# Step in which the low part of the third query group's weights is made: 6 in place of 8

## The edit

The entry `("q", 2)` moves from the list of step 8 to the end of the list of step 6. VectorE's subtraction for the low part of query group 2 is then its third one in step 6, and step 8 keeps one. The order of all subtractions over the kernel, the order of the high parts and the semaphore counts stay the same; so does every other instruction.

```diff
-SPLIT_AT = {5: [("q", 0)], 6: [("q", 1), ("kv", 0)], 8: [("q", 2), ("kv", 1)], 9: [("q", 3), ("kv", 2)], 10: [("kv", 3)],
+SPLIT_AT = {5: [("q", 0)], 6: [("q", 1), ("kv", 0), ("q", 2)], 8: [("kv", 1)], 9: [("q", 3), ("kv", 2)], 10: [("kv", 3)],
             11: [("o", 2)], 12: [("o", 3)], 13: [("o", 0)], 14: [("o", 1)]}
```

## What the kernel has to compute

```python
def xattn(x, ctx):                                   # x, ctx: (16, 64, 256)
    q = rope(rms_norm((x @ wq).reshape(B, 64, 16, 128), q_norm_w))
    k = rope(rms_norm((x @ wk).reshape(B, 64, 4, 128), k_norm_w))
    k_ctx = rms_norm((ctx @ wk_ctx).reshape(B, 64, 4, 128), k_norm_w)
    k_full, v_full = concat([k_ctx, k]), concat([ctx @ wv_ctx, x @ wv])
    probs = softmax(q @ k_full.T / sqrt(128) + causal_mask)
    return (probs @ v_full) @ wo

x = x + tanh(g_xattn) * xattn(layernorm(x), ctx)
x = x + tanh(g_ffn) * ffn(layernorm(x))              # silu(x Wg) * (x Wu), then Wd; weights rounded to fp8
```

## Where the time went without the edit

| | |
|---|---|
| median of 3 runs | 306.92 us (306.76 to 307.05) |
| profiled execution | 306.83 us, its span 305.0 us |
| PE (TensorE matmul) busy | 292.4 us, 96% |
| DVE (VectorE) busy | 230.3 us, 76% |
| ACT (ScalarE) busy | 235.0 us, 77% |
| POOL (GpSimd) busy | 183.5 us, 60% |
| chain that ended last | PE 70%, DVE 12%, ACT 6%, issue 4%, POOL 3%, DMA 2% |
| granted TensorE clock | 1.0 of full speed |

### One profiled run, no edit

How to read it: one execution, slowest core, us unless ns; L and a number is a source line. 1 busy time by engine, 2 the same in 40 slices (tenths; PEclk the granted TensorE clock), 3 DMA queues, 4 the chain that set the end, 5 groups by cost and what they waited for, 6 DMA issues and landing times.

```text
span 305.0 us, 6572 instructions
## 1 busy us (share of the span) xinstructions
PE 292.4 (96%) x2203; PEld 233.7 (77%) x2203; DVE 230.3 (76%) x497; ACT 235.0 (77%) x898; POOL 183.5 (60%) x181
## 2 busy tenths in 40 slices
PE   8898999999999999999999999999999999998976
PEld 3354666667787888888888888888888888886865
DVE  1669998889899967889975876777775865786553
ACT  2586789977888788898988778868888788877622
POOL 1446685668748696447945687457845686555230
PEclk9999999999999999999999999999999999999999
DMA  6999100000000010000000010000000000000001
GB/s 200 381 391 398 42 17 2 0 1 20 2 2 1 2 34 2 0 2 26 13 0 2 0 38 1 2 0 20 1 2 0 3 18 2 0 2 17 3 0 38
DMA packets 6722, 12.86 MB, mean 42 GB/s; under 512 B 800, under 2 KB 4256, under 8 KB 6688
## 3 DMA queue, kind: packets, MB, share of 16 engines
q1 hardware_dynamic: 6688, 12.43, 11.5%
HBM read 11.38 MB, written 1.05 MB: 41 GB/s over the span
## 4 chain that ended last, share of the span: by engine, by line
PE 70%; DVE 12%; ACT 6%; issue 4%; POOL 3%; DMA 2%; SPq 1%; DVEq 0%; POOLq 0%
PE ps_scores L714 8%; PE ps_attn L762 7%; PE ps_q L416 6%; PE ps_transposed L439 6%; PE ps_kv L416 6%; PE ps_y L460 6%; PE ps_ff L568 5%; PE ps_probs L439 5%; PE ps_y L453 4%; PE ps_q L421 3%; PE ps_ff L590 3%; PE ps_y L469 3%; PE ps_kv L421 3%; PE ps_kv L427 2%; DMA q_raw<-in_wq_dram 2%
## 5 line engine op out<-in xcount | busy, mean ns | idle before, releaser
L970 ACT ACTIVATE probs<-ps_scores,exp_bias,q_scale 128x128 f32<-128x128 f32 x128 | 57.0, 460 | 9.6 <-DVE exp_bias L1276 9.6
L1458 POOL TENSOR_TENSOR q_rot<-q_rot,q_sin 128x512 f32<-128x512 f32 x31 | 40.2, 1296 | 30.6 <-DVE q_sin L1139 30.6
L1538 POOL TENSOR_TENSOR probs<-probs,row_inv 128x512 f32<-128x512 f32 x32 | 36.5, 1139 | 18.9 <-DVE row_inv L1363 18.9
L1436 POOL TENSOR_TENSOR q_scale<-ssq_eps,minus_half 128x4 f32<-128x4 f32 x32 | 36.8, 1151 | 12.8 <-DVE ssq_eps L1326 11.7
L795 ACT ACTIVATE squares<-ps_q 128x128 bf16<-128x128 f32 x128 | 34.0, 288 | 8.9 <-DVE q_sin L1139 5.2
L714 PE MATMUL ps_scores<-kt,qt 128*64 128x128 f32 x512 | 34.4, 276 | 2.6 <-DVE ps_scores L1099 2.6
L762 PE MATMUL ps_attn<-pt,values 128*128 128x256 f32 x128 | 33.4, 383 | 0.0
L714 PEld LDWEIGHTS ps_scores<-kt,qt 128*64 128x64 f32 x512 | 28.0, 137 | 6.3 <-ACT qt L882 3.0
L946 ACT ACTIVATE pt<-ps_probs 128x512 f32<-128x512 f32 x32 | 19.2, 601 | 11.6 <-PE ps_probs L439 11.2
L795 ACT ACTIVATION_READ_ACCUMULATOR squares<-ps_q 128x1 f32 x128 | 27.4, 218 | 0.0
L1447 POOL TENSOR_TENSOR fuse_lo<-fuse,fuse_hi 128x256 fp32r<-128x256 f32 x21 | 15.4, 732 | 20.0 <-ACT fuse_hi L804 20.0
(11 more groups left out here) (201 smaller groups left out, 837.9 us busy)
## 6 DMA issues: line engine op xcount, KB each, us to landing
q_raw<-in_wq_dram SPq DMA_DIRECT2D x4, 512.0 KB, 8.3
o_raw<-in_wo_dram SPq DMA_DIRECT2D x4, 512.0 KB, 12.3
ctx_t<-in_ctx_dram SPq DMA_DIRECT2D x8, 128.0 KB, 2.6
out_dram<-x_sb SPq DMA_DIRECT2D x8, 128.0 KB, 1.7
stage<-in_gate_w_dram SPq DMA_DIRECT2D x2, 384.0 KB, 10.1
stage<-in_up_w_dram SPq DMA_DIRECT2D x2, 384.0 KB, 11.1
x_sb<-in_x_dram SPq DMA_DIRECT2D x1, 768.0 KB, 13.1
stage<-in_down_w_dram SPq DMA_DIRECT2D x2, 384.0 KB, 13.1
```

Source lines behind the costliest of these rows:

```text
L970: last = nc.scalar.activation(probs[:, i, :], ps_s[:, i * P:(i + 1) * P], ACT.Exp, bias=exp_bias[:, i:i + 1], scale=q_scale[:, k % 2, i:i ...
L1436: return nc.gpsimd.tensor_tensor(dst, src, minus_half[:, 0:src.shape[1]], ALU.pow)
L1458: nc.gpsimd.tensor_tensor(q_rot[:, :, :], q_rot[:, :, :], q_sin[:, :, :], ALU.add)\
L1538: nc.gpsimd.tensor_tensor(probs[:, :, :], probs[:, :, :], row_inv[:, :].unsqueeze(2).broadcast_to([P, 4, P]), ALU.mult).then_inc(probs_rea ...
```

## Measured

The edit hardly moved the run time (-0.23%).

| | before | after |
|---|---|---|
| median of 20 runs each | 306.81 us (306.59 to 308.48) | 306.25 us (306.13 to 306.70) |
| ratio after / before | | 0.9977, 95% interval 0.9968 to 0.9985 |
| profiled execution, span | 306.83 us, 305.0 us | 306.20 us, 304.3 us |
| PE, DVE, ACT, POOL busy | 292.4, 230.3, 235.0, 183.5 us | 292.3, 229.7, 234.5, 183.4 us |
| share of the ending chain: PE, DVE, ACT | 70%, 12%, 6% | 73%, 10%, 5% |

The kernel is faster by 0.56 us by the medians and by 0.23% by the ratio, whose interval reaches from 0.15% to 0.32%.

The account below looks back on a forecast made before the run. TensorE was taken to bound the kernel: 0.64 us gained less 0.1 us is 0.5 us, about 0.4 to 0.5 us after a possible later loss, giving 306.45 us, range 305.8 to 307.2.

Parts of the forecast that it names:

- The wait at the start of step 9 goes: Start of step 9: TensorE's idle 0.64 us at 95.14, waiting for VectorE's low part, goes; 0.64 us off the path.
- The added 1.2 us of VectorE fit into its idle stretch of step 6: Step 6: the added subtraction of 1.23 us just fits into VectorE's 1.33 us wait for GpSimd's ln_inv.
- GpSimd's ln_inv: Step 6: ln_inv loses about 0.2 us beside the added subtraction; 0.1 us reaches TensorE's turn of the probabilities.
- GpSimd's q_scale and the subtraction kv_lo hold each other up: Step 6: side by side, q_scale took 1.98 us and kv_lo 2.06 us in place of 1.23.
- Part of the gain may be lost at the next group's subtraction: Next group's subtraction ends only at 104.15, moving only if VectorE does; 0.5 us gain becomes about 0.4 to 0.5.
- The likeliest case: Whole kernel: time within 0.2% (0.61 us) of before, chance 0.50; predicted 306.45 us.
- The way to slower: Step 6: q_scale held until the third subtraction ends, probabilities 1.2 us late in step 7, 307.5 us; slower 0.13.
- The rival reading: Step 8, from the experiments: shorter VectorE queue gains through earlier reciprocals and earlier step 9; no chance given.

## Looking back

### Why the prediction was right in direction and near in size

The main cause: the third query group's low part no longer comes last at the start of step 9. TensorE, busy for 96% of the span, started its projection there 1.24 us after the start of the turn (the transposition) of the queries and starts it now after 0.36 us, 0.88 us less. Of that 0.11 us were already lost in step 7, and 0.28 us are given back in step 10; the rest, 0.49 us, is still there 30 us later and agrees with the gain that the runs measured (306.81 to 306.25 us by the medians, ratio 0.9977, interval 0.9968 to 0.9985; 0.51 us without three long executions of the kernel before). The forecast was 306.45 us, and that it came so near is in part luck: two of its terms were too small and cancel in part.

Step by step:

- **The wait at the start of step 9 goes, worth 0.64 us.** The mechanism was right, the term was too small: 0.88 us. The forecast took the idle time that the row prints, 0.64 us before the matmul at 95.14. That idle is counted from the modelled end of the matmuls ahead of it, and where there is no wait the next matmul starts 0.36 us after the start of a turn whose recorded length is 0.60 us. So a wait on TensorE is better read from start to start: 1.24 us against 0.36 us. With the order of the two subtractions of step 8 exchanged, and VectorE's queue as long as before, the projection moved 1.14 us later and the kernel took 308.02 against 306.87 us: this wait passes to the end in full.
- **The added 1.2 us of VectorE fit into its idle stretch of step 6.** Right: the idle before xn, VectorE's next large instruction there, went from 1.33 to 0.35 us, and xn itself started within 0.2 us of where it stood. The place counts: the same subtraction put in step 7, where VectorE has no such stretch, ended the same first wait and gained nothing (306.82 against 306.87 us), as the fourth group's low part then ended at 104.26 and TensorE waited for that one.
- **GpSimd's ln_inv (the layer norm's factor, made just ahead of the probabilities) loses about 0.2 us beside it, of which 0.1 us reaches TensorE.** Right: it took 0.70 in place of 0.54 us, and the turn of the probabilities came 0.11 us later. With a memset of the same tile in the subtraction's place ln_inv took 0.54 us and the 0.11 us were gone, though the reciprocals came nearly as late. The Trainium skill, SBUF — State Buffer, section Who interferes with whom, says that a VectorE instruction with two SBUF inputs contends with a GpSimd instruction that reads SBUF, and that the issue order decides who blocks. The trace agrees for ln_inv: the subtraction, begun first, took its usual 1.21 us and ended at 77.97, and ln_inv, begun at 77.68, ended 0.41 us after that, at 78.38. It does not for q_scale (GpSimd's power of four columns, 75.72 to 77.70), which had begun before that subtraction and did not lengthen it.
- **GpSimd's q_scale and the subtraction kv_lo hold each other up (1.98 us, and 2.06 us in place of 1.23).** The subtraction's half was read wrongly, though the sum does not use it: in step 8 of the kernel before q_scale took 1.93 us beside two subtractions of the same size, and they took 1.21 us each. What differs in step 6 is a GpSimd multiplication of 128x512 that had begun before kv_lo and ran for 0.98 us beside it (74.15 to 75.76, kv_lo from 74.78). That this one lengthens kv_lo is the reading that is left; no run took it away.
- **Part of the gain may be lost at the next group's subtraction.** It was named, but taken at about 0.1 us at most; it is 0.28 us. This is the second term that was mis-sized. VectorE leaves step 8 1.2 us earlier, yet step 9 begins with a wait for ScalarE's squares (1.29 us), so the fourth group's subtraction moves only 0.51 us, while TensorE wants it 0.90 us earlier by the times of the trace. It had 0.11 us to spare: it ended at 104.15, TensorE starts 0.25 us after the end of a low part that it waits for, and the projection of step 10 started at 104.51. So 0.90 - 0.11 - 0.51 = 0.28 us are lost. With the fourth group's subtraction moved into step 8 as well, the kernel took 306.01 us, and the distance in step 10 was back at 0.35 us.
- **The two errors cancel in part**: 0.88 - 0.11 - 0.28 = 0.49 us against a forecast of 0.4 to 0.5 us. The likeliest case was put within 0.2%. The ratio says 0.23%, with 0.2% inside its interval; without the three long executions of the kernel before it is 0.17%. So which side of that line the change lies on hangs on whether they are counted.
- **The way to slower** (GpSimd's q_scale held up by the third subtraction too) did not happen: q_scale took 1.98 us before and after, and 1.99 us with the memset in the subtraction's place.

The rival reading, that a shorter VectorE queue in step 8 makes the gain by itself, is refuted: with that queue filled again by the fourth group's subtraction the kernel was 0.86 us faster than before, not equal to it.

### What to carry to other kernels

When a producer is moved out of a wait of the bounding engine, read the wait as the distance between starts against the same distance in a step without a wait. Then go on to the next place where that engine consumes from the same producer: if that result ends within the time gained, the gain is cut to what the producer itself moves forward, and here moving the next item as well brought 0.26 us more. Put the moved work where its engine waits for somebody else, and count what it does to an engine that works beside it: here it cost 0.11 us.

### What the runs showed of the hardware that was not expected

In 11 of the 71 executions of the kernel before and the four variants run beside it the mean granted clock is 0.994 in place of 1.0, and the time is 1.4 to 2.0 us above the median of the others (for the kernel before 308.32 to 308.49 us against 306.67 to 307.17 us). In the profiled execution of the kernel with the subtractions of step 8 exchanged, which is one of them, the loss lies in one place near the end; its stretches of 5 us (length, busy time of PE, PEld, DVE, ACT and POOL, granted clock, DMA share, GB/s):

```profile
280.00:285.00 5.00, 3.14 (x36) 2.61 (x34) 2.50 (x7) 3.69 (x13) 2.06 (x2) 1.00 0.01 3
285.00:290.00 5.00, 5.00 (x36) 4.79 (x35) 0.99 (x3) 2.39 (x10) 1.77 (x2) 0.66 0.01 2
```

The same stretches of the kernel before, in an execution whose clock stays at 1.0:

```profile
280.00:285.00 5.00, 3.14 (x34) 2.65 (x33) 3.33 (x8) 3.23 (x11) 1.85 (x3) 1.00 0.02 3
285.00:290.00 5.00, 5.00 (x57) 4.75 (x56) 1.80 (x5) 3.56 (x13) 1.04 (x1) 1.00 0.01 2
```

The clock fell to a mean of 0.66 of full speed (2.4 GHz) for one stretch: by single microseconds it is 0.55, 0.50, 0.50 and 0.75 from 285 to 289, so most of that time was at the level of 1.2 GHz, and it is 1.00 again from 289. The stretch of 5 us at 0.66 costs 5 x 0.34 = 1.7 us, an estimate from its row. Just ahead of it TensorE was busy for only 3.14 of 5 us, with one idle time of 1.86 us; but the kernel before has the same 3.14 us and the same idle time of 1.86 us, and its clock stayed at 1.00. So the lull alone does not decide it. What decides between executions no run here shows. The changed kernel had none above 306.70 us in 20 executions, against three of 20 in the kernel before; but its two variants, with the fourth subtraction moved or with the memset, had 3 of 24, so nothing shows that the change has a part in it.

A second finding: in step 8 of the kernel before GpSimd's power of four columns took 1.93 us beside two VectorE subtractions that kept their 1.21 us each:

```profile
93.84 1.93 POOL L1436 TENSOR_TENSOR q_scale<-ssq_eps,minus_half 128x4 f32<-128x4 f32 x1
```

The same operation on the keys' four columns took 1.01 us in step 9 (k_inv, 97.34 us). So where the two engines meet, one can take nearly twice its time while the other keeps its own.
